# Turning du by eight transposes, and running the fronts' convolution as four 64x64 tiles on TensorE

## What was changed

First, `du` is stored by blocks: the 512 positions of a half, formerly in order (r, j, t) with r = 2, j = 4, t = 64, are now written as (j, r, t), so that the two 64-position blocks of one j lie side by side. `turn_du` then turns each 128x128 block by one transpose, 8 in all, instead of 16 matmuls of a 128x64 block against the identity. GpSimd's multiplication is issued once for each half instead of mostly once for both.

Second, the front's convolution is divided anew. TensorE takes five units (h, pair of chunks): the four pairs of half 0 and the last pair of half 1. A unit is 9 taps x 4 matmuls, each with a 64x64 diagonal on one quadrant (64 rows by 64 columns) of the array and 512 positions: two halves of the partitions times the two chunks of the pair. VectorE keeps the first three pairs of half 1. The channels of the second chunk arrive with their partition halves swapped, so ScalarE applies SiLU to that chunk in two instructions of 64 partitions and to the first chunk in one. The start of Y for half 0 in layer 0 (D times u) is done half by VectorE and half by ScalarE.

```diff
--- before.py
+++ after.py
@@ -125,7 +125,7 @@
         stats = sb("stats", [P, NCH, 6])
         gn = sb("gn", [P, 8])
         xn = region("G", 2 * T).rearrange("p (n t) -> p n t", t=T)
-        diag = region("a", 9 * P).rearrange("p (a t) -> p a t", a=9)
+        diag = region("a", 2 * 9 * HP).rearrange("p (h a t) -> p h a t", h=2, a=9)
         acc = region("H", 4 * T).rearrange("p (b t) -> p b t", b=2)
         normed = whole("duT").rearrange("p (a h t) -> p a h t", a=2, h=2)
 
@@ -204,7 +204,6 @@
         xn_done, pr_done, pad_done = sem("xn_done"), sem("proj_done"), sem("pad_done")
         border = sem("border_done")
         diag_done, cv_done, cvd_done, silu_done = sem("diag_done"), sem("conv_pe"), sem("conv_dve"), sem("silu_done")
-        yi_done = sem("y_started")
         zx, zp, zs = sem("z_norm"), sem("z_proj"), sem("z_silu")
         k_mu, k_yc, k_sq, k_var, k_rs = sem("mu_done"), sem("centred"), sem("squared"), sem("var_done"), sem("rstd")
         k_yn, k_yl, k_yg, k_op, k_res = sem("normed"), sem("affine"), sem("gated"), sem("out_proj"), sem("residual")
@@ -313,6 +312,10 @@
 
             own = by_pool(ly, p, n)
             return sum(1 for x in range(p * NS + n + 1) if by_pool(ly, x // NS, x % NS) == own)
+
+        def blocks(v):
+
+            return v.rearrange("p (j r t) -> p j r t", r=2, j=4)
 
         def b_pair(i):
 
@@ -360,14 +363,12 @@
 
             def turn_du(s, st, prepped):
                 e = s.e
-                e.wait_ge(du_done, st.it + 1)
+                e.wait_ge(du_done, 2 * st.it + 2)
                 e.wait_ge(delta_done, prepped)
                 for j in range(4):
                     for h in range(2):
-                        for r in range(2):
-                            at = 2 * P * r + HP * j
-                            m = e.matmul(ps[HP * r:HP * r + HP, M0 + j // 2, (j % 2) * 2 * P + h * P:(j % 2) * 2 * P + h * P + P],
-                                         du[:, h, at:at + HP], ident[:, :], start=True, stop=True)
+                        m = e.transpose(ps[:, M0 + j // 2, (j % 2) * 2 * P + h * P:(j % 2) * 2 * P + h * P + P],
+                                        du[:, h, j * P:j * P + P], ident[:, :])
                 m.then_inc(dut_ps, 1)
 
             def inputs(s, ly, st, n):
@@ -677,22 +678,22 @@
                 e.wait_ge(delta_done, st.p + 1)
                 if it:
                     e.wait_ge(dut_ps, it)
-                d, o = delta[:, st.p % 2], du[:, :, :]
-                if ly == 1 and st.k % 2:
-                    for h in range(2):
-                        i = e.tensor_tensor(o[:, h, :].rearrange("p (g w h) -> p g w h", g=2, w=16),
-                                            d[:, h, :].rearrange("p (g w h) -> p g w h", g=2, w=16), order(1, 1, st.nat, h), ALU.mult)
-                else:
-                    u = V[:, :, st.nat * T:st.nat * T + T]
-                    if st.k % 2:
-                        u = V[:, :, :].rearrange("p s (h w) -> p s w h", w=W)[:, :, st.nat * ROWS:st.nat * ROWS + ROWS, :]
-                        d, o = d.rearrange("p s (a b) -> p s a b", a=ROWS), o.rearrange("p s (a b) -> p s a b", a=ROWS)
+                for h in range(2):
+                    u = order(ly, st.k % 2, st.nat, h)
+                    d = delta[:, st.p % 2, h, :]
+                    o = blocks(du[:, h, :])
+                    if len(u.shape) == 4:
+                        for r in range(2):
+                            i = e.tensor_tensor(o[:, :, r, :].rearrange("p j (w h) -> p j w h", w=4),
+                                                d[:, 2 * P * r:2 * P * r + 2 * P].rearrange("p (j w h) -> p j w h", j=4, w=4),
+                                                u[:, r].rearrange("p (j w) h -> p j w h", j=4), ALU.mult)
+                    else:
+                        u = u.rearrange("p (r j t) -> p r j t", r=2, j=4) if len(u.shape) == 2 else u.rearrange("p (r j) t -> p r j t", r=2)
+                        o, d = o.rearrange("p j r t -> p r j t"), d.rearrange("p (r j t) -> p r j t", r=2, j=4)
                         if ly == 0 and st.back:
-                            u = u[:, :, ::-1, ::-1]
-                    elif ly == 0 and st.back:
-                        u = u[:, :, ::-1]
-                    i = e.tensor_tensor(o, d, u, ALU.mult)
-                i.then_inc(du_done, 1)
+                            u = u[:, ::-1, ::-1, ::-1]
+                        i = e.tensor_tensor(o, d, u, ALU.mult)
+                    i.then_inc(du_done, 1)
 
             def diagonal(s, ly, st, n):
                 e, p = s.e, st.p
@@ -789,13 +790,18 @@
             return q * per + (CR + n + 1)
 
         padv = ypad[:, :, :].rearrange("p s (a b) -> p s a b", a=PW)
-        CP = 4
-
-        turns = [(0, 0), (1, 0), (0, 1), (1, 1), (0, 2), (0, 3), (1, 2), (0, 4), (1, 3), (0, 5), (0, 6), (0, 7)]
-        assert len(turns) == NCH + CP
-
-        def silu_of(q, h, c):
-            return of(q, turns.index((h, c)), NCH + CP)
+        by_pe = [(0, 0), (0, 1), (1, 3), (0, 2), (0, 3)]
+        by_dve = [0, 1, 2]
+        NPE, NDVE = len(by_pe), len(by_dve)
+
+        turns = [(0, 0), (1, 0), (0, 1), (1, 1), (1, 3), (0, 2), (1, 2), (0, 3)]
+
+        def silu_of(q, h, p):
+            return of(q, turns.index((h, p)), len(turns))
+
+        def conv_bank(n):
+
+            return (6, 0)[n % 2]
 
 
         def dve_front(e, ly, q):
@@ -821,8 +827,9 @@
             e.tensor_tensor(gn[:, 4:5], gn[:, 3:4], ps[:, 0, 2:3], ALU.add).then_inc(gn_v, 1)
             e.wait_ge(gn_a, of(q, 1, 2))
             e.scalar_tensor_tensor(gn[:, 7:8], gn[:, 2:3], -1.0, gn[:, 6:7], ALU.mult, ALU.mult).then_inc(gn_v, 1)
-            for tap in range(9):
-                i = e.tensor_scalar(diag[:, tap, :], ident[:, :], w["cw"][:, 0, tap:tap + 1], None, ALU.mult)
+            for h in range(2):
+                for tap in range(9):
+                    i = e.tensor_scalar(diag[:, h, tap, :], pair[:, :], w["cw"][:, h, tap:tap + 1], None, ALU.mult)
             i.then_inc(diag_done, 1)
             e.wait_ge(gn_v, of(q, 3, 4))
             for c in range(NCH):
@@ -831,31 +838,29 @@
                 e.tensor_scalar(xn[:, c % 2, :], xT[:, c * T:c * T + T], gn[:, 6:7], gn[:, 7:8],
                                 ALU.mult, ALU.add).then_inc(xn_done, 1)
 
-            for p in range(CP):
+            for n, p in enumerate(by_dve):
                 last = min(2 * p + 2, NCH - 1)
                 e.wait_ge(pad_done, of(q, 2 * last + 1, 2 * NCH))
-                if p >= 2:
-                    e.wait_ge(silu_done, silu_of(q, 1, p - 2))
-                dst = acc[:, p % 2, :].rearrange("p (a b) -> p a b", a=16)
+                if n >= 2:
+                    e.wait_ge(silu_done, silu_of(q, 1, by_dve[n - 2]))
+                dst = acc[:, n % 2, :].rearrange("p (a b) -> p a b", a=16)
                 for tap in range(9):
                     src = padv[:, 1, 16 * p + tap // 3:16 * p + tap // 3 + 16, tap % 3:tap % 3 + W]
                     if tap == 0:
                         e.tensor_scalar(dst, src, w["cw"][:, 1, 0:1], w["cb"][:, 1:2], ALU.mult, ALU.add).then_inc(cvd_done, 1)
                     else:
-                        e.wait_ge(cvd_done, of(q, 9 * p + tap - 1, 9 * CP))
+                        e.wait_ge(cvd_done, of(q, 9 * n + tap - 1, 9 * NDVE))
                         e.scalar_tensor_tensor(dst, src, w["cw"][:, 1, tap:tap + 1], dst, ALU.mult, ALU.add).then_inc(cvd_done, 1)
 
+            e.wait_ge(cvd_done, of(q, 9 * NDVE - 1, 9 * NDVE))
             if ly == 0:
-                for n, h in enumerate((1, 0)):
-                    if h == 0:
-                        e.wait_ge(cv_done, of(q, NCH - 1, NCH))
-                    else:
-                        e.wait_ge(cvd_done, of(q, 9 * CP - 1, 9 * CP))
-                    e.wait_ge(silu_done, silu_of(q, h, (NCH, CP)[h] - 1))
-                    e.tensor_scalar(Y[:, h, :], V[:, h, :], dall[:, h:h + 1], None, ALU.mult).then_inc(yi_done, 1)
+                for h, n in ((1, by_pe.index((1, 3))), (0, NPE - 1)):
+                    e.wait_ge(cv_done, of(q, n, NPE))
+                    e.wait_ge(silu_done, of(q, turns.index((1, 2) if h else (0, 3)), len(turns)))
+                    x = L if h else L // 2
+                    e.tensor_scalar(Y[:, h, 0:x], V[:, h, 0:x], dall[:, h:h + 1], None, ALU.mult)
             else:
-                e.wait_ge(cv_done, of(q, NCH - 1, NCH))
-                e.wait_ge(cvd_done, of(q, 9 * CP - 1, 9 * CP))
+                e.wait_ge(cv_done, of(q, NPE - 1, NPE))
                 for d in range(2):
                     for h in range(2):
                         e.tensor_scalar(skip[:, d, h, :], ident[:, :], w["dsum"][:, d, h:h + 1], None, ALU.mult)
@@ -874,14 +879,18 @@
                     e.matmul(ps[:, 2 + 2 * (c % 2) + h, :], w["win"][:, h * P:h * P + P], xn[:, c % 2, :],
                              start=True, stop=True).then_inc(pr_done, 1)
             e.wait_ge(diag_done, of(q, 0, 1))
```

(53 more changed lines are left out.)

## The computation

```python
xz = x @ w_in
xc, z = jnp.split(xz, 2, axis=-1)
xc = conv_general_dilated(xc, conv_w, (1, 1), padding 1, feature_group_count=256) + conv_b
xa = jax.nn.silu(xc)
dts, Bp, Cp = split(x_flat @ w_xproj)          # ranks 8, states 16, 16
xs = stack([x_flat, x_t, flip(x_flat), flip(x_t)])   # u, four directions
delta = softplus(dts @ w_dt + b_dt)
def step(h, inp):
    u_i, d_i, b_i, c_i = inp
    dA = jnp.exp(d_i[..., None] * A)
    h = h * dA + (d_i * u_i)[..., None] * b_i[:, None, :]
    y = jnp.einsum('gdn,gn->gd', h, c_i)
    return (h, y)
ys = scan(step) + u * D                        # added up over the directions
y = layernorm(y) * ln_w + ln_b
y = y * silu(z)
return y @ w_out
```

## Where the time went without the edit

| what | value |
|---|---|
| median of 3 runs | 18033.1 us (18027.1 to 18037.32) |
| the profiled execution, its own time | 18027.1 us |
| the profiled execution, span | 18025.1 us |
| mean granted TensorE clock | 0.934 |
| PE busy | 15012.2 us (83%) |
| VectorE (DVE) busy | 13619.0 us (76%) |
| ScalarE (ACT) busy | 13995.2 us (78%) |
| GpSimd (POOL) busy | 10867.5 us (60%) |

### One profiled run, no edit

The page is one execution under the profiler, slowest core; times in us unless marked ns, Lnnn a source line. Parts: engine busy times, 40 slices in busy tenths (PEclk is TensorE's granted clock), DMA queues, the critical chain, the costliest instruction groups (busy, mean ns, idle before and its releaser), DMA issues. The chain is left out here.

```text
span 18025.1 us, 718816 instructions
## 1 busy us (share of the span) xinstructions
PE 15012.2 (83%) x323012; PEld 8219.5 (46%) x323012; DVE 13619.0 (76%) x14016; ACT 13995.2 (78%) x23911; POOL 10867.5 (60%) x5044
## 2 busy tenths in 40 slices
PE   8888998777898898777888899877798889877777
PEld 4554554333554555333455455433355455533333
DVE  8997998445998899643899799844599889964333
ACT  5775997996775889799577689799677588979933
POOL 7995998002997899300799599800299789930000
PEclk9999999888999999988999999988899999998887
DMA  1221222000221222000122122200022122200033
GB/s 52 62 62 48 75 76 64 1 1 25 62 62 49 68 72 77 25 1 3 54 60 62 49 74 77 63 1 1 25 61 62 50 67 73 78 25 1 5 118 126
DMA packets 489934, 909.32 MB, mean 50 GB/s; under 512 B 87060, under 2 KB 93862, under 8 KB 483256
## 3 DMA queue, kind: packets, MB, share of 16 engines
q1 hardware_dynamic: 486840, 863.21, 16.1%
HBM read 656.30 MB, written 38.80 MB: 39 GB/s over the span
## 5 line engine op out<-in xcount | busy, mean ns | idle before, releaser
L716 POOL TENSOR_TENSOR arena<-xT,arena 128x1024 f32<-128x1024 f32 x4096 | 9608.0, 2400 | 278.1 <-DVE xT L613 215.1
L613 DVE TENSOR_TENSOR_SCAN xT<-arena,ps 128x512 f32<-128x512 f32 x7168 | 8595.1, 1262 | 342.9 <-issue 230.1
L537 ACT ACTIVATE arena<-arena,na 128x512 f32<-128x512 f32 x8192 | 5707.1, 716 | 1953.9 <-DVE xT L613 1920.8
L392 PEld LDWEIGHTS ps<-arena 64*64 64x64 f32 x262144 | 4352.3, 138 | 3909.0 <-DVE xT L613 2441.2
L392 PE MATMUL ps<-arena 64*64 64x64 f32 x262144 | 4916.2, 225 | 1059.3 <-DVE xT L613 979.3
L414 PE MATMUL ps<-arena,pair 128*64 128x512 f32 x16384 | 4291.0, 624 | 17.4 <-POOL arena L716 17.4
L1281 POOL TENSOR_SCALAR_AFFINE_SELECT arena<-arena 128x128 f32<-128x128 f32 x128 | 49.3, 385 | 4345.3 <-ACT arena L1204 4345.3
L1176 PE MATMUL ps<-arena,w2pick 128*32 128x512 f32 (+3 forms) x13824 | 1811.0, 667 | 932.9 <-ACT arena L1204 785.1
L1219 ACT ACTIVATE arena<-VY,arena 128x2048 f32<-128x2048 f32 (+41 forms) x1536 | 2073.3, 1423 | 110.6 <-PE ps L1176 108.3
L1260 DVE COPY arena<-ps 128x512 f32<-128x512 f32 (+2 forms) x576 | 356.1, 644 | 1836.4 <-PE ps L1152 1836.4
L1176 PEld LDWEIGHTS ps<-arena,w2pick 128*32 128x32 f32 x13824 | 438.8, 125 | 2188.1 <-issue 929.5
(11 more groups left out here) (228 smaller groups left out, 12198.4 us busy)
## 6 DMA issues: line engine op xcount, KB each, us to landing
arena<-c_rows_dram SPq DMA_DIRECT2D x4096, 128.0 KB, 2.9
arena<-arena SPq DMA_DIRECT2D x640, 256.0 KB
arena<-in_u_dram SPq DMA_DIRECT2D x64, 1024.0 KB, 7.3
residual_dram<-xT SPq DMA_DIRECT2D x10, 2048.0 KB, 6.7
xT<-residual_dram SPq DMA_DIRECT2D x48, 256.0 KB, 5.5
xT<-in_xT_dram SPq DMA_DIRECT2D x4, 2048.0 KB, 8.0
xT<-in_xT_dram SPq DMA_DIRECT2D x32, 256.0 KB, 5.3
xT<-residual_dram SPq DMA_DIRECT2D x4, 2048.0 KB, 7.9
```

The lines of the kernel that those rows point to most:

```text
L392: m = e.matmul(b[HP * x:HP * x + HP, u, at:at + HP], duT[HP * r:HP * r + HP, it % 2, j, g * HP:g * HP + HP], D[HP * r:HP * r + HP, 2 * q + ...
L537: e.activation(decay[:, j % NA, :], turned(d) if st.turn_b else d, ACT.Exp, scale=w["na"][:, st.kw, g, q:q + 1]).then_inc(a_ready, 1)
L613: e.tensor_tensor_scan(H[:, 2 * (i % NHS) + h, :], decay[:, j % NA, :], b_pair(i)[:, h, :], first, ALU.mult, ALU.add).then_inc(scan_done, 1)
L716: e.tensor_tensor(G[:, 2 * (i % NGS):2 * (i % NGS) + 2, :], H[:, 2 * (i % NHS):2 * (i % NHS) + 2, :], c.to_broadcast([P, 2, T]), ALU.mult) ...
```

## Forecast, written ahead of the run

The prediction took TensorE's convolution to end the front and VectorE to pace the scan stages. From 18033 us it took 138 us for the fronts and 8 us for the stages' starts: 17887, rounded to 17890 us, range 17840 to 17965 us.

## Timing with the edit

The edit saved 1.5% of the run time.

The changed kernel takes 17771.25 us (median of 3, 17754.52 to 17774.17) against 18033.1 us before: 262 us less, a ratio of 0.9853 with a 95% interval of 0.983 to 0.9875. The forecast was 17890 us with a range of 17840 to 17965 us, so the kernel gained nearly twice what was expected.

The account below looks back on a forecast made before the run.

Parts of the forecast that it names:

- the front: Front: TensorE sets the end; its convolution falls from 61.97 to 42 us, net 17 us a front, 138 us over 8 fronts.
- the scan stages: Scan stages: VectorE sets the pace, almost none of its idle is from TensorE; halving du's turn saves 8 us in all.
- side costs: Front: nine more small diagonals, about 1 us, and a longer tail, about 1.5 to 2 us, set against TensorE's saving.
- the 8% loss of overlap: Front convolution: four quadrants at 512 columns lose some 8% against fully side by side, 42 us instead of 38.7 us.
- The starts: Starts of the 8 scan stages: the only place where halving du's turn pays, at most 1 us each.
- GpSimd: Scan steps: GpSimd's multiplication may grow by up to 0.6 us a step and fits in its 1.2 us idle.
- The strongest way to a slower kernel: Front: quadrants overlap only in twos, convolution takes 77 us, kernel 18180 us; slower by over 0.2% had chance 0.05.

## Afterwards

### Why the prediction was wrong: right about the front, blind to the scan stages

**The main cause of the gain beyond the forecast.** In the timelines TensorE's matmuls stand in the order of the program, and in 248 of the 256 scan steps the turn of du for the next step stood in the middle, for 2.04 us (the other 8 stand at the stages' starts). Behind it TensorE had little slack to catch up, so inputs of the scans came late, by 0.25 to 0.32 us at a time in the step that was looked at, and VectorE waited. Eight transposes do the turn in 1.13 us. The new turn alone, with the old front, took the kernel from 18032.17 to 17924.88 us: 107 us. VectorE's waits that ended right behind the inputs of its own scans fell in it from 417.2 to 289.0 us. With the new storage of du but the turn still by sixteen matmuls it took 18034.08 us; with the transposes issued three times (2.94 us a step) 18279.63 us, and those waits rose to 639.5 us.

**The front: right.** The forecast was that TensorE ends the front, that the convolution falls from 61.97 to 42 us, less about 3 us of side costs, 17 us a front and 138 us in all (8 times 17 is 136; the forecast does not hang on it). Measured: 38.86 us, and the eight fronts together 152.8 us shorter, 19.1 us each. The term that was off is the 8% loss of overlap taken over from the scan's short matmuls; with 512 columns there was none (0.864 us a group of four against 0.861 us for one matmul). The extra diagonals and the longer tail came as said, but cost 4.0 us and not 3: the convolution starts 1.4 us later in the mean of the eight fronts, and the tail is 2.6 us longer.

**The scan stages: this step failed.** The prediction read that VectorE's scans idled 53.8 us in 46 steps "and almost none of it from TensorE", and that halving the turn pays only at a stage's start, 8 us in all. Measured: 105.3 us less in the eight scan stages. The starts were sized right: the idle time ahead of the eight first scans fell from 70.1 to 63.5 us. The rest was missed, by three readings. First, 38.3 of those 53.8 us were labelled "issue", which names no engine, and did not count as TensorE's; but every one of the 708 waits so labelled over the whole span (263.8 us) ended 0.12 us after TensorE had made the inputs of that scan. After the change there were 408 such waits of 147.5 us. Second, the view lists the scans of each direction's first chunk in a row of their own, which was left out: 37.0 us idle in the same 46 steps, 30.0 of it put down to TensorE by name (17.6 us of it at the two stages' starts). Third, each wait costs more than its idle time: scans that run back to back overlap (one starts every 1.17 us), while a lone one takes 1.25 us, and with fewer interruptions VectorE's busy time in scans fell by another 25.7 us (8595.1 + 1230.4 against 8573.3 + 1226.5).

**TensorE's load was in sight.** For one turn of n (one of the 16 states of a step) TensorE makes inputs (1.16 us) and a sum (1.08 us), which overlap a little: fed without a gap it starts a new turn every 2.10 us. VectorE's two scans take 2.34 us, and a turn lasts 2.6 us in all in layer 0. The turn of du, two projections and the turn of B come on top for TensorE, which before was busy in 89% of the scan stages' time, against 95% for VectorE and 97% for GpSimd (9937.8, 10575.1 and 10768.3 of 11107.9 us). An engine that is nearly as full as the fullest is not off the path, even where the waits name it for only 2.8 us.

**GpSimd: right.** Its multiplication was to grow by up to 0.6 us a step and fit. It grew by 48 us in all (0.2 us a step), and with that form and sixteen matmuls for the turn the kernel took 18034.08 us, no change.

**The strongest way to a slower kernel** (quadrants overlapping only in twos, 1.72 us a group, 18180 us) did not occur: a group took 0.864 us.

**Why the gain is not larger.** TensorE's turn is 233 us shorter with the new turn alone, but the time is only 107 us shorter, while the 232 us more of the threefold transposes cost 247 us. The windows of the second scan stage of after, cut into its first 100 us, the next 300 us and the rest, show how full the engines are (us, busy us and count of PE, PEld, DVE, ACT, POOL, granted clock, DMA share, GB/s):

```profile
1593.00:1693.00 100.00, 80.06 (x2196) 49.87 (x2196) 80.88 (x82) 85.00 (x208) 84.31 (x49) 0.87 0.30 80
1693.00:1993.00 300.00, 275.50 (x7852) 161.09 (x7852) 289.65 (x292) 278.07 (x666) 300.00 (x150) 1.00 0.28 77
1993.00:3021.00 1028.00, 919.02 (x26080) 537.67 (x26076) 985.48 (x971) 913.71 (x2161) 1013.71 (x513) 0.98 0.27 74
```

and the 300 us of before that correspond to the second line:

```profile
1744.00:2044.00 300.00, 280.05 (x8020) 167.03 (x8009) 290.12 (x291) 278.21 (x665) 300.00 (x142) 1.00 0.28 78
```

GpSimd is busy in 300.00 of 300 us, but it was so before too, so this alone does not say what limits the stage. Over all eight scan stages its busy share rose from 96.9% (10768.3 of 11107.9 us) to 98.2% (10801.9 of 11002.7 us): it is the fullest engine in both kernels, and its idle time, from 340 down to 201 us, is all that these stages can still lose while its work stays as it is. It idled 278.1 us ahead of its weighing before and 138.2 us after, and waits of VectorE for GpSimd's subtraction ahead of the softplus rose from 104.3 us in 9 to 142.5 us in 41. Yet 300.1 of the 396.8 us that VectorE still idles ahead of its scans end right behind TensorE's inputs. Both readings are from traces; no run made GpSimd's work shorter, and which engine gives the next gain is not shown.

**What stays open.** By their medians the two parts do not add up: alone they gave 107.3 and 115.7 us, together 262, so 39 us seem to come only with both. The 95% intervals (79 to 139, 90 to 150 and 225 to 307 us) are wide enough that there may be no excess at all. In the profiled execution of the new front alone, the slowest of its four, the scan stages were 68 us longer than before; TensorE was at the lower clock of 1.2 GHz in them for 759.3 us instead of 677.5 us. With both parts that time was 713.0 us, against 655.7 us with the new turn alone, and the scan stages were only 7 us longer. That fits a fuller TensorE being hurt more by a lower clock, but no run isolates it.

### What to carry to other kernels

When an engine works off a stream in order for the engine that sets the pace, add up its work for one turn of the inner loop before calling a burst on it hidden: here TensorE could do a turn in 2.10 us while the two scans took 2.34 us, so a 2 us burst takes at least some eight turns to work off (an estimate, 2 / 0.24), and scans may start late in each of them. Read "issue" in front of the pacing engine's instructions against the end of what they read from; here the short ones that repeated at one place of the step were a late producer, each ending 0.12 us after it. A view that splits one instruction into several rows has to be read in all of them. Small diagonal or block matmuls that use a quarter of the array were worth spreading over four quadrants at 512 columns, and the turn by transposes was worth 107 us where no wait of its own named it.

### What the runs showed of the hardware

Four 64x64 float32 tiles with 512 columns ran wholly side by side: 45 groups in 38.86 us at a granted clock of 1.00, the level of 2.4 GHz. In each group two tiles of different rows and columns write to one PSUM bank, on different partitions, and the four records of a pass start within 0.02 us of each other. The Trainium skill, page "TensorEngine Tiling (Array Packing)", section "Gotcha 1: PSUM Pressure", says "Different row tiles cannot access same PSUM bank simultaneously"; here no time was lost by it (0.864 us a group against 0.861 us for one matmul), so for tiles that also differ in their columns the trace does not agree.

Turning eight 128x128 float32 blocks took 1.09 us by transposes (8 records) and 1.97 us by sixteen matmuls of 64 columns of weights (32 records), 0.136 against 0.246 us a block, both at the level of 2.4 GHz. The Trainium skill, page "TensorE: Matmul & The Clock Gate", section "Terms", calls the transpose mode "4× faster for FP32"; it does not say against what. In this kernel the transposes are 1.8 times faster than the sixteen matmuls, whose records start in pairs 0.006 us apart.

Back-to-back scans of 128x512 start every 1.17 us and a lone one takes 1.25 us, so that every interruption of VectorE costs some 0.08 us beyond the wait itself.
